# One over the square root in four normalisations: seed and three Newton steps, or one power operation on GpSimd

## The chip, the cores and the metric

The kernel runs on one core of a Trainium2 chip. The metric is the device time in microseconds (us) of one execution; the time before is the median of three runs, 665.9 us (665.06 to 673.15).

## The reference

A transformer block on `src` of 4 x 1024 tokens of 128 values. What matters here is where it normalises: four times per token, each over 128 values.

```python
h = _layernorm(x) * (1 + ca) + sa                  # first:  (x - m) / sqrt(v + eps)
attn = sliding attention over h, 16 heads, window 32
y = _layernorm(h + attn, ln1_g, ln1_b)             # second: (x - mu) * rsqrt(var + EPS) * g + b
y = _layernorm(y + relu(y @ W1 + b1) @ W2 + b2, ln2_g, ln2_b)   # third
x = x + ga * y
h = _layernorm(x) * (1 + cb) + sb                  # fourth
x = x + gb * (mixture of the best 2 of 8 experts(h) + shared expert(h))
```

## The kernel before

The 4096 tokens are 32 tiles of 128, and 8 units `u` of four tiles. A unit's tile is 128 partitions by 4 x 128 values; its statistics are 128 x 4 values each (variance `vn[..., 0]`, one over the root `vn[..., 1]`, minus the mean times that `nmean`).

Five programs, one for each engine, run one list of steps `k` from -22 to 97. At each step each engine does, in the fixed order of its own program, what the dictionaries name for that step: `LN1_A` is the statistics of the first normalisation, `LN1_N` its application, `LN1_B` scale and shift, and so on for LN2 to LN4. Steps -22 to -1 prepare (first normalisation of units 0 and 1, their head layout by way of DRAM, masks and constants built by GpSimd at steps -19, -14 and -11), steps 0 to 63 are the attention with the other work between, and the rest up to 97 is a tail in which the last units go through LN2, the small feed-forward net, LN3, LN4, the gate and the sending of their rows to the experts. `LATE` gives units 5, 6 and 7 steps of their own there. At step `ALIAS` (67) ScalarE, VectorE and GpSimd wait until all 32 attention tiles have been added (`p_att`, L1109), since buffers are used anew from there. After the steps the experts' tiles run (L576 to L594 on TensorE), and then the sum.

A normalisation goes over three engines. VectorE (`stats`, L750 to L760) takes mean and variance, adds EPS and forms the integer seed of one over the root, and tells GpSimd (`v_seed`). GpSimd (`rstd`, L1071 to L1083) refines the seed, forms `nmean` and tells (`p_rstd`) ScalarE (`normalise`, L603; L606), or for units 6 and 7 in LN2 to LN4 VectorE (L762; L765), which apply it. Scale is on VectorE (L775), shift on GpSimd (L1118, L1127, L1133) or VectorE.

Other work in GpSimd's queue that this document names: the sum of attention and input L1109; the lower halves of hidden values L1087 and L1092; the residual L1121; the payload of a unit L1213 and L1216, which TensorE transposes at L512 and for which ScalarE at L717 first waits until the rows sent two units before (`d_sent`) have left; and the indirect DMAs that send rows, L1141, eight for each unit over five steps.

Of the kernel before, what the change touches and what calls it, by code (L numbers as in the profile page):

```python
# [9 lines left out]
I32 = mybir.dt.int32  # L10
ALU = mybir.AluOpType
# [3 lines left out]
P = 128  # L15
# [7 lines left out]
EPS = 1e-5  # L23
# [7 lines left out]
NSC = 16  # L31
# [43 lines left out]
def adaln_block_kernel(nc, src, c_t, wmod, ln1_g, ln1_b, ln2_g, ln2_b, aw1, ab1, aw2, ab2,  # L75
                       gate_t, w1_t, b1_t, w2_t, b2_r, out):
    ctx = ExitStack()
    with ctx:
        def sb(name, shape, dt=F32, stack=ctx):
            return stack.enter_context(nc.sbuf_tensor(name, shape, dt))  # L80

        def sem(name):
            return ctx.enter_context(nc.semaphore(name))

        V, A, T, G, Y = nc.vector, nc.scalar, nc.tensor, nc.gpsimd, nc.sync
# [22 lines left out]
        id16 = sb("id16", [P, P], F16)  # L108
        idb = sb("idb", [P, P], BF16)
        i2 = sb("i2", [64, 32], F16)  # L110
        qm3 = sb("qm3", [96, 3, 4])
        qmask = sb("qmask", [96, 4])
        d32 = sb("d32", [32, 4, 32], BF16)
        smm = sb("smm", [32, 3, 96], BF16)
        stm = sb("stm", [P, 3, F], BF16)
        ones16 = sb("ones16", [1, P], F16)
        st6 = sb("st6", [P, NSC, 4, 6])
        mv = sb("mv", [P, NSC, 4, 2])
        vn = sb("vn", [P, NSC, 4, 3])
        nmean = sb("nmean", [P, NSC, 4])  # L120
        PAY = sb("PAY", [P, 2, 4, 2, ROW], I32)
        RT = sb("RT", [P, 2, 4, 5, 8])
# [9 lines left out]
        codes = sb("codes", [P, 8])  # L132
        eoff = sb("eoff", [P, 8])
        lower = sb("lower", [P, P], BF16)
        onesb = sb("onesb", [P, P], BF16)
# [44 lines left out]
        tri = sb("tri", [1, 8, 8])  # L180
# [24 lines left out]
        ones2 = sb("ones2", [2, P], F16)  # L205
# [18 lines left out]

        c_made = sem("c_made")
        MADE = {name: n + 1 for n, name in enumerate(
            "id qm d32 smm vp one id16 idb i2 stm ones onesb lower tok codes gt iota tri ones2 padr".split())}


        m_full = [sem(f"m_full{i}") for i in range(8)]  # L230
# [8 lines left out]
        s_dve = sem("s_dve")  # L239
# [4 lines left out]
        v_seed = [sem(f"v_seed{i}") for i in range(4)]  # L244
# [3 lines left out]
        s_pool = sem("s_pool")  # L248
# [5 lines left out]
        def bc(v):  # L254
            return v.unsqueeze(1).broadcast_to([P, 4, D])

        def unit(t, u):
            return t[:, 4 * u:4 * u + 4, :]
# [50 lines left out]
        def tile_of(step, part):  # L309
            i = step - LAG[part]  # L310
            return i if 0 <= i < NTL else None
# [429 lines left out]
        def vector_program():  # L741
            count = 0

            def did(ins):
                nonlocal count
                count += 1
                ins.then_inc(s_dve, 1)
                return count

            def stats(ln, slot, view):  # L750
                for i in range(4):
                    z = V.bn_stats(st6[:, slot, i, :], view[:, i, :])
                V.wait_ge(s_dve, did(z))
                for i in range(4):
                    z = V.bn_aggr(mv[:, slot, i, :], st6[:, slot, i, :])
                V.wait_ge(s_dve, did(z))
                va, y = vn[:, slot, :, 0], vn[:, slot, :, 1]
                V.wait_ge(s_dve, did(V.tensor_scalar(va, mv[:, slot, :, 1], EPS, None, ALU.add)))
                V.tensor_scalar(y.bitcast(I32), va.bitcast(I32), -0.5, float(0x5F3759DF), ALU.mult,  # L759
                                ALU.add).then_inc(v_seed[ln], 1)  # L760

            def normalise(ln, slot, u, o, view):  # L762
                V.wait_ge(p_rstd[ln], u + 1)
# [5 lines left out]
            def scaled(ln, u, view, scale):  # L769

                if (ln, u) in normed:
                    V.wait_ge(s_dve, normed[ln, u])
                else:
                    V.wait_ge(a_norm[ln], u + 1)
                return V.tensor_tensor(view, view, scale, ALU.mult)  # L775
# [16 lines left out]
            for k in range(FIRST, LAST + 1):  # L792
                if k == ALIAS:
                    V.wait_ge(p_att, NT)
                for n in QUERIES.get(k, ()):
# [6 lines left out]
                    for h in range(4):  # L802
                        z = V.tensor_scalar(QB[0:96, n % 4, :, :, 32 * h:32 * h + 32], q, qmask[:, h:h + 1], None, ALU.mult)
# [18 lines left out]
                for u in LN3_A.get(k, ()):  # L822
                    Hu = unit(H, u)
                    V.wait_ge(*full("ff2", u))
                    V.tensor_tensor(Hu, bank("ff2", u)[:].rearrange("p (t d) -> p t d", d=D), Hu, ALU.add).then_inc(
                        frees("ff2", u), 1)
                    V.wait_ge(*freed("ff2", u))
                    stats(2, u, Hu)
# [83 lines left out]
                for u in LN1_A.get(k, ()):  # L912
                    V.wait_ge(d_x[u], 16)
                    stats(0, u, unit(X, u))
# [4 lines left out]
                for u in LN2_A.get(k, ()):  # L919
                    V.wait_ge(p_att, 4 * u + 4)  # L920
                    stats(1, 8 + u, unit(H, u))
                for u in LN2_B.get(k, ()):
                    z = scaled(1, u, unit(H, u), bc(rows[:, 0, :]))
# [12 lines left out]
                for u in LN4_B.get(k, ()):  # L936
                    z = scaled(3, u, unit(H, u), bc(MOD[:, u // 2, CB1, :]))
# [58 lines left out]
                if k == -14:  # L996
                    for s in (0, KB - 32):
                        z = V.memset(KS[0:96, :, :, s:s + 32], 0.0)
# [26 lines left out]
            for step in range(NTL + 3):  # L1025
                i = tile_of(step, "first_rest")
# [9 lines left out]
                i = tile_of(step, "send")  # L1036
# [15 lines left out]
        def gpsimd_program():  # L1052
            count = 0

            def did(ins):
                nonlocal count
                count += 1
                ins.then_inc(s_pool, 1)
                return count
# [5 lines left out]
            def zeros_then(t, value=0.0):  # L1065
                G.wait_ge(s_pool, did(G.memset(t, value)))

            def diag(t, base_=0):
                return select(t, ALU.not_equal, 1.0, base_, [[-1, t.shape[-1]]], 1)

            def rstd(ln, slot, u):  # L1071

                va, y, t = vn[:, slot, :, 0], vn[:, slot, :, 1], vn[:, slot, :, 2]
                G.wait_ge(v_seed[ln], u + 1)
                half = did(G.tensor_scalar(va, va, -0.5, None, ALU.mult))  # L1075
                minus = did(G.tensor_scalar(nmean[:, slot], mv[:, slot, :, 0], -1.0, None, ALU.mult))
                for i in range(3):
                    z = did(G.tensor_tensor(t, y, y, ALU.mult))
                    G.wait_ge(s_pool, z)
                    G.wait_ge(s_pool, did(G.tensor_tensor(t, t, va, ALU.mult)))  # L1080
                    G.wait_ge(s_pool, did(G.tensor_scalar(t, t, 1.5, None, ALU.add)))
                    G.wait_ge(s_pool, did(G.tensor_tensor(y, y, t, ALU.mult)))
                G.tensor_tensor(nmean[:, slot], nmean[:, slot], y, ALU.mult).then_inc(p_rstd[ln], 1)  # L1083

            def rest(u, j):
# [3 lines left out]
            def shared_rest(u, j):  # L1089
                rh, rl = hidden(u)  # L1090
                G.wait_ge(*freed("sh1", u, j))
                G.tensor_tensor(rl[:, j, :], r32s[:, j % 2, :], rh[:, j, :], ALU.subtract).then_inc(p_srest, 1)  # L1092

            zeros_then(ident[:])
            diag(ident[:]).then_inc(c_made, 1)
            for k in range(FIRST, LAST + 1):
# [8 lines left out]
                for u in LN3_A.get(k, ()):  # L1105
                    rstd(2, u, u)
# [7 lines left out]
                for u in LN1_A.get(k, ()):  # L1114
                    rstd(0, u, u)
# [6 lines left out]
                for u in LN2_A.get(k, ()):  # L1122
                    rstd(1, 8 + u, u)
# [34 lines left out]
                if k == -14:  # L1158
                    zeros_then(VP[:])
                    for r in range(2):  # L1160
                        vv = VP[:, r].rearrange("p (i hh) c -> p i hh c", hh=2)
                        for hh in range(2):
                            z = G.memset(vv[:, :, hh, 16 * hh + 8:16 * hh + 9], 1.0)
# [19 lines left out]
                if k == 4:  # L1183
# [5 lines left out]
                    for e in range(8):  # L1189
                        G.memset(codes[:, e:e + 1], float(8 - e))  # L1190
                        z = G.memset(eoff[:, e:e + 1], float(e * CAP))
# [16 lines left out]
                for u in PAYLOAD.get(k, ()):  # L1208
# [6 lines left out]
                    half = PAY[:, u % 2].bitcast(F16)  # L1215
# [96 lines left out]
        scalar_program()  # L1312
        vector_program()
        gpsimd_program()
        sync_program()

# [36 lines left out]
```

## Time and profile before

| | |
|---|---|
| median of 3 runs | 665.9 us (665.06 to 673.15) |
| profiled execution | 665.14 us |
| its span, from first to last instruction | 663.6 us |
| granted TensorE clock, mean | 0.842 of full speed |
| busy: TensorE / VectorE / GpSimd / ScalarE | 76% / 70% / 63% / 50% |
| experts' tiles begin, about | 502 us |

The profiled execution took 1.5 us more than its span. Busy shares are means over stages: preparation up to about 56 us, attention up to about 355 us, the tail up to about 500 us, experts and sum after it.

### The profile page before, as it was taken

The numbers are of one execution on the slowest core, as the hardware profiler recorded it, in microseconds if no ns is written. First come the engines' busy times: TensorE is split into PE (matmuls) and PEld (weight loads), VectorE is DVE, ScalarE is ACT, GpSimd is POOL, SyncE is SP. The second block draws the span as 40 slices with busy tenths as digits, with TensorE's granted clock in tenths as the row PEclk, the third lists the DMA queues.
The fourth block names the chain that finished last, engine by engine and source line by source line (L and its number), as shares of the span: only waits on it lengthen the run. The fifth ranks groups of instructions, "written<-read, shape, count | busy, mean of one in ns | idle before, by whom it ended". The sixth has DMA issues, their size and how long they took to land. (4 is left out here: it accounts for less than half of the span.)

```text
span 663.6 us, 17730 instructions
## 1 busy us (share of the span) xinstructions
PE 502.2 (76%) x6259; PEld 335.9 (51%) x6259; DVE 461.8 (70%) x1231; ACT 332.9 (50%) x778; POOL 421.2 (63%) x837
## 2 busy tenths in 40 slices
PE   2379998998989787877874538691876999999900
PEld 1134665565655455545452314450544888888700
DVE  2676785877786876985458376884574788888718
ACT  2104756776885475475664435563623444544300
POOL 4653745577886478485776767776570666666645
PEclk9655997998997799689696767895977999999965
DMA  6222331212120020000000000000032444433159
GB/s 168 81 72 72 98 92 57 82 51 83 32 67 2 1 82 18 2 22 15 14 24 1 24 18 18 17 18 17 25 105 42 85 85 85 91 79 82 37 135 245
DMA packets 69336, 38.86 MB, mean 59 GB/s; under 512 B 37871, under 2 KB 64629, under 8 KB 69252
## 3 DMA queue, kind: packets, MB, share of 16 engines
q1 hardware_dynamic: 64484, 29.25, 17.9%
q0 software_dynamic: 4544, 8.47, 4.2%
q8 instruction: 53, 0.87, 0.6%
q14 instruction: 31, 0.25, 0.1%
q10 hardware_dynamic: 224, 0.02, 0.0%
HBM read 18.59 MB, written 14.76 MB: 50 GB/s over the span
## 5 line engine op out<-in xcount | busy, mean ns | idle before, releaser
L1222 POOL DMA_INDIRECT scr_back<-ysb,XM x78 | 79.3, 1017 | 60.8 <-DVE ysb L1042 46.0
L736 ACT ACTIVATE g<-ps,b1c 128x256 f32<-128x256 f32 x156 | 61.2, 474 | 77.7 <-PE ps L578 73.8
L1022 DVE TENSOR_REDUCE mx<-ps 128x4 f32<-128x384 f32 x128 | 67.3, 551 | 21.9 <-PE ps L388 21.3
L642 ACT ACTIVATE PT<-ps 128x512 f32<-128x512 f32 x128 | 70.3, 595 | 22.1 <-PE ps L347 22.1
L1141 POOL DMA_INDIRECT scr_rows<-PAY,SL x64 | 68.9, 1076 | 15.3 <-issue 14.4
L385 PE MATMUL ps<-smm,d 32*128 32x384 bf16 x128 | 47.4, 371 | 13.5 <-DVE mx L1022 9.8
L1034 DVE TENSOR_TENSOR gl<-g,gh 128x512 f16<-128x512 f32 x78 | 55.7, 714 | 2.7
L591 PE MATMUL ps<-w2c,gh 128*128 x312 | 56.8, 220 | 0.7 <-DVE gl L1034 0.7
L592 PE MATMUL ps<-w2c,gh 128*128 x312 | 56.5, 219 | 0.0
L593 PE MATMUL ps<-w2c,gl 128*128 x312 | 56.5, 219 | 0.0
L1033 DVE CAST gh<-g 128x512 f16<-128x512 f32 x78 | 34.7, 445 | 29.0 <-PE ps L594 20.6
L347 PE MATMUL ps<-QB,KS 97*128 97x256 f16 x256 | 54.4, 297 | 0.0
L344 PE MATMUL ps<-stm,idb 128*128 128x512 bf16 x128 | 54.1, 422 | 0.0
L576 PE MATMUL ps<-xT,w1h 128*128 128x256 f16 x156 | 43.5, 279 | 8.1 <-DMA xT<-scr_rows 7.8
L388 PE MATMUL ps<-KS,QB 96*128 96x96 f16 x512 | 48.8, 225 | 0.0
L669 ACT ACTIVATE VP<-ps 128x64 f32<-128x64 f32 x128 | 21.7, 223 | 52.7 <-PE ps L404 52.7
L365 PE MATMUL ps<-PT,VP 128*32 128x64 f32 x2048 | 46.8, 239 | 1.0 <-ACT VP L669 1.0
L1075 POOL TENSOR_SCALAR vn<-vn 128x4 f32<-128x4 f32 x32 | 8.9, 278 | 56.7 <-DVE vn L759 56.4
L365 PEld LDWEIGHTS ps<-PT,VP 128*32 128x32 f32 x2048 | 35.8, 121 | 16.6 <-issue 13.4
L578 PE MATMUL ps<-xT,w1l 128*128 128x256 f16 x156 | 43.1, 276 | 0.0
L577 PE MATMUL ps<-xT,w1h 128*128 128x256 f16 x156 | 43.1, 276 | 0.0
L388 PEld LDWEIGHTS ps<-KS,QB 96*128 96x128 f16 x512 | 28.2, 104 | 27.0 <-issue 27.0
(230 smaller groups left out, 1526.7 us busy)
## 6 DMA issues: line engine op xcount, KB each, us to landing
stg<-in_w_t SPq DMA_DIRECT2D x18, 256.0 KB, 2.8
KS<-scr_heads SPq DMA_DIRECT2D x24, 128.0 KB, 2.5
QS<-scr_heads SPq DMA_DIRECT2D x24, 128.0 KB, 2.9
X<-in_src SPq DMA_DIRECT2D x8, 256.0 KB, 5.1
H<-scr_back SPq DMA_DIRECT2D x8, 256.0 KB, 4.9
YB<-scr_back SPq DMA_DIRECT2D x8, 256.0 KB, 5.5
out<-X SPq DMA_DIRECT2D x8, 256.0 KB, 3.2
scr_back<-ysb,XM POOLq DMA_INDIRECT x78
```

The costliest lines, as they stand in the source:

```text
L347: t = T.matmul(ST[hf][:, 256 * gg:256 * gg + 256], KS[0:97, g, b % 2, 64 * jb:64 * jb + 128], QB[0:97, n % 4, g, 2 * j:2 * j + 2, :].rearr ...
L365: t = T.matmul(VO[32 * j:32 * j + 32, 64 * r:64 * r + 64].rearrange("p (c q) -> p c q", c=2), VP[:, k % 2, h, :], p, start=(hh == 0), stop ...
L388: t = T.matmul(SM[i][:, 96 * g:96 * g + 96], QB[0:96, n % 4, g, c, :], KS[0:96, g, (u // 2) % 2, 32 * cb:32 * cb + 96], start=False, stop= ...
L591: T.matmul(o, gh[:, i % NG, cs], wh, start=(j == 0), stop=False)
L592: T.matmul(o, gh[:, i % NG, cs], wl, start=False, stop=False)
L593: T.matmul(o, gl[:, i % NG, cs], wh, start=False, stop=False)
L642: A.activation(PT[:, k % 2, hf, :], ST[hf][:], ACT.Exp).then_inc(a_exp, 1)
L736: z = A.activation(g32[:, i % NG, TOKS * j:TOKS * j + TOKS], bank("first", i, half)[:, TOKS * jj:TOKS * jj + TOKS], ACT.Gelu, bias=b1f[:, ...
L1022: V.tensor_reduce(mx[:, n % 2, c, :], SM[c % 2][:, 0:384].rearrange("p (g k) -> p g k", g=4), AX.X, ALU.max).then_inc(v_max, 1)
L1034: V.tensor_tensor(gl[:, i % NG, cs], g32[:, i % NG, cs], gh[:, i % NG, cs], ALU.subtract).then_inc(v_g, 1)
L1141: G.indirect_dma_start(rows_d, bass.IndirectOffsetOnAxis(ap=SL[:, u % 2, c, t:t + 1], axis=0), PAY[:, u % 2, t, c, :], None).then_inc(d_se ...
L1222: G.indirect_dma_start(back_d, bass.IndirectOffsetOnAxis(ap=XM[:, i, c, 1:2], axis=0), ysb[:, i % NY, c, :], None, bounds_check=2 * NT * P ...
```

## The change

In `rstd` the twelve instructions of the three Newton steps and the product with -0.5 go; in their place stands one element-by-element power of two 128 x 4 operands, the variance plus EPS and a tile that holds -0.5. VectorE no longer forms the seed and no longer waits for the sum with EPS before it. The tile `mhalf` is filled once at the start, and its place in the list of things made comes first; `vn` holds two values for each tile where it held three.

```diff
+        mhalf = sb("mhalf", [P, 4])
...
-                va, y = vn[:, slot, :, 0], vn[:, slot, :, 1]
-                V.wait_ge(s_dve, did(V.tensor_scalar(va, mv[:, slot, :, 1], EPS, None, ALU.add)))
-                V.tensor_scalar(y.bitcast(I32), va.bitcast(I32), -0.5, float(0x5F3759DF), ALU.mult,
-                                ALU.add).then_inc(v_seed[ln], 1)
+                V.tensor_scalar(vn[:, slot, :, 0], mv[:, slot, :, 1], EPS, None, ALU.add).then_inc(v_seed[ln], 1)
...
-                va, y, t = vn[:, slot, :, 0], vn[:, slot, :, 1], vn[:, slot, :, 2]
+                y = vn[:, slot, :, 1]
                 G.wait_ge(v_seed[ln], u + 1)
-                half = did(G.tensor_scalar(va, va, -0.5, None, ALU.mult))
                 minus = did(G.tensor_scalar(nmean[:, slot], mv[:, slot, :, 0], -1.0, None, ALU.mult))
-                for i in range(3):
-                    z = did(G.tensor_tensor(t, y, y, ALU.mult))
-                    G.wait_ge(s_pool, z)
-                    G.wait_ge(s_pool, did(G.tensor_tensor(t, t, va, ALU.mult)))
-                    G.wait_ge(s_pool, did(G.tensor_scalar(t, t, 1.5, None, ALU.add)))
-                    G.wait_ge(s_pool, did(G.tensor_tensor(y, y, t, ALU.mult)))
+                G.wait_ge(c_made, MADE["half"])
+                z = did(G.tensor_tensor(y, vn[:, slot, :, 0], mhalf[:], ALU.pow))
+                G.wait_ge(s_pool, max(minus, z))
                 G.tensor_tensor(nmean[:, slot], nmean[:, slot], y, ALU.mult).then_inc(p_rstd[ln], 1)
...
+            G.memset(mhalf[:], -0.5).then_inc(c_made, 1)
             zeros_then(ident[:])
```

## Rows read from the trace of the kernel before

**Rows 1.** The page's head and its busy times (share of the span).

```profile
span 663.6 us, 17730 instructions
...
PE 502.2 (76%) x6259; PEld 335.9 (51%) x6259; DVE 461.8 (70%) x1231; ACT 332.9 (50%) x778; POOL 421.2 (63%) x837
```

**Rows 2.** Busy times by stretch: PE, PEld, DVE, ACT, POOL, then granted clock.

```profile
150.00:200.00 50.00, 45.78 (x670) 28.44 (x669) 39.81 (x122) 37.85 (x96) 40.62 (x95) 0.91 0.21 60
...
365.00:400.00 35.00, 15.34 (x101) 8.04 (x101) 20.20 (x70) 14.27 (x24) 24.98 (x75) 0.70 0.06 20
...
508.00:630.00 122.00, 120.93 (x1445) 102.45 (x1446) 97.00 (x189) 58.04 (x149) 73.82 (x73) 1.00 0.37 76
```

**Rows 3.** The chain that ended last, its start (start, us, what).

```profile
479.12 0.58 ACT r32s L612
```

**Rows 4.** GpSimd in order of time (start, us, instruction): preparation.

```profile
5.75 0.24 POOL L1075 TENSOR_SCALAR vn<-vn 128x4 f32<-128x4 f32 x1 [4.22 <-DVE vn L759]
5.97 0.21 POOL L1076 TENSOR_SCALAR nmean<-mv 128x4 f32<-128x4 f32 x1
6.16 0.19 POOL L1078 TENSOR_TENSOR vn<-vn 128x4 f32<-128x4 f32 x1
6.43 0.26 POOL L1080 TENSOR_TENSOR vn<-vn 128x4 f32<-128x4 f32 x1
...
9.38 0.20 POOL L1082 TENSOR_TENSOR vn<-vn 128x4 f32<-128x4 f32 x1
9.66 0.20 POOL L1083 TENSOR_TENSOR nmean<-nmean,vn 128x4 f32<-128x4 f32 x1
...
13.62 1.25 POOL L1118 TENSOR_TENSOR H<-H,MOD 128x512 f32<-128x512 f32 x1
...
38.74 1.41 POOL L1118 TENSOR_TENSOR H<-H,MOD 128x512 f32<-128x512 f32 x1
```

**Rows 5.** GpSimd by line, over the span (busy us, mean ns).

```profile
L1141 POOL DMA_INDIRECT scr_rows<-PAY,SL x64 | 68.9, 1076 | 15.3 <-issue 14.4
...
L1082 POOL TENSOR_TENSOR vn<-vn 128x4 f32<-128x4 f32 x96 | 21.0, 219 | 8.0
```

**Rows 6.** VectorE in order of time: preparation.

```profile
5.29 0.17 DVE L758 TENSOR_SCALAR vn<-mv 128x4 f32<-128x4 f32 x1
5.49 0.17 DVE L759 TENSOR_SCALAR vn<-vn 128x4 int32<-128x4 int32 x1
...
10.46 0.30 DVE L978 TENSOR_SCALAR MOD<-MOD 128x128 f32<-128x128 f32 x1
11.64 0.90 DVE L775 TENSOR_TENSOR H<-H,MOD 128x512 f32<-128x512 f32 x1 [0.88 <-ACT H L606]
```

**Rows 7.** ScalarE in order of time: its longest wait for `rstd` in attention.

```profile
260.83 1.65 ACT L606 ACTIVATE H<-H,nmean,vn 128x128 f32<-128x128 f32 x4 [4.03 <-POOL nmean L1083]
```

**Rows 8.** VectorE in order of time: tail.

```profile
345.60 0.24 DVE L857 RECIPROCAL rden<-ps 128x16 f32<-128x16 f32 x1
...
367.71 0.87 DVE L752 BATCH_NORM_STATS2 st<-X 128x6 f32<-128x128 f32 x4 [2.74 <-POOL H L1109]
...
381.18 1.21 DVE L765 TENSOR_SCALAR H<-H,vn,nmean 128x128 f32<-128x128 f32 x4 [8.09 <-POOL nmean L1083]
...
397.61 3.88 DVE L765 TENSOR_SCALAR H<-H,vn,nmean 128x128 f32<-128x128 f32 x4 [2.67 <-POOL nmean L1083]
...
417.09 1.14 DVE L765 TENSOR_SCALAR H<-X,vn,nmean 128x128 f32<-128x128 f32 x4 [1.04 <-POOL nmean L1083]
...
447.21 1.21 DVE L765 TENSOR_SCALAR H<-X,vn,nmean 128x128 f32<-128x128 f32 x4 [0.68 <-POOL nmean L1083]
```

**Rows 9.** TensorE in order of time: transposes in the tail.

```profile
401.04 1.01 PE L512 MATMUL ps<-id,PAY 128*128 128x128 f16 x8 [7.28 <-POOL PAY L1216]
...
461.61 1.01 PE L512 MATMUL ps<-id,PAY 128*128 128x128 f16 x8 [14.12 <-POOL PAY L1216]
```

**Rows 10.** ScalarE in order of time: handshake in the tail.

```profile
451.60 0.69 ACT L612 ACTIVATE r32s<-ps,b1c 128x512 f32<-128x512 f32 x1 [3.78 <-POOL rl L1092]
```

More of the change, by code:

```diff
@@ L118, in adaln_block_kernel @@
         mv = sb("mv", [P, NSC, 4, 2])
-        vn = sb("vn", [P, NSC, 4, 3])
+        vn = sb("vn", [P, NSC, 4, 2])
+        mhalf = sb("mhalf", [P, 4])
         nmean = sb("nmean", [P, NSC, 4])
@@ L226, in adaln_block_kernel @@
         MADE = {name: n + 1 for n, name in enumerate(
-            "id qm d32 smm vp one id16 idb i2 stm ones onesb lower tok codes gt iota tri ones2 padr".split())}
+            "half id qm d32 smm vp one id16 idb i2 stm ones onesb lower tok codes gt iota tri ones2 padr".split())}
         m_full = [sem(f"m_full{i}") for i in range(8)]
```

## Prediction

> **What bounds the kernel now.** I began with the page's head and busy times [rows 1]: no engine is full over the span, and GpSimd at 63% is not the busiest, so the averages say nothing about GpSimd's small instructions. The table of stretches comes next [rows 2]. In attention TensorE is busy 45.8 of 50 us, but GpSimd is too with 40.6; in the experts' stage TensorE is busy 120.9 of 122 us at full clock, and nothing in this change runs there; in the tail, 365 to 400 us, TensorE is busy 15.3 of 35 us and GpSimd 25.0, so there the limit is a sequence of waits and not a full engine. The chain of waits that ended last can be followed back only to 479 us [rows 3], after the last normalisation. The tail and the preparation therefore have to be read in the engines' own order of time, looking in brackets for who was waited for [rows 4, 6, 8 to 10]. Two things stand out. In the preparation GpSimd's queue runs almost without a gap from `rstd` through its masks to the shift L1118, for which TensorE's first transposes wait [rows 4]. In the tail VectorE stands idle for `rstd` up to 8.09 us at a time [rows 8], and TensorE for GpSimd's payload 7.28 and 14.12 us [rows 9]. So `rstd` is on the path in the preparation and in the tail, and mostly beside other work in the attention and not present in the experts' stage.
>
> **What goes and what comes, for one normalisation.** Before, from the start of L1075 at 5.75 to the end of L1083 at 9.86 is 4.11 us [rows 4]: fifteen instructions at a spacing of 0.2 to 0.3 us, each waiting for the one before it. After, three are left: L1076, whose successor starts 0.19 us after it; the power, X; and L1083, 0.20 us, which starts 0.08 us after the end of what it waits for (L1082 from 9.38 lasts 0.20, L1083 starts at 9.66). That makes 0.47 + X, say 0.5 + X, and a saving D = 3.6 - X. VectorE loses one instruction and one wait, 0.20 us from start to start [rows 6]. The fill of `mhalf` comes in a stretch in which GpSimd then waits 4.22 us for its first statistics [rows 4], and its wait on `c_made` is long met: both cost nothing. If that cover were gone, it would cost one small fill, once. The other waits on `c_made` move up by one count, in the same order.
>
> **The price X.** No power runs in the trace, so X is bounded from both sides. Below, it can't be cheaper than the same 128x4 shape with one multiplication, 0.22 us [rows 5], so it can't bring more than D = 3.4. Above, the dearest routine that GpSimd runs there for a step of 128 rows is the indirect DMA at 1.08 us [rows 5], giving D = 2.5. I take X = 0.7, between them and nearer to neither, so D = 2.9. Two ways in which X could lie outside are rivals below.
>
> **Preparation.** Unit 0: with `rstd` earlier by 2.9, ScalarE is done 2.9 us earlier, but VectorE reaches L775 only after L978, from 10.46 on, in place of 11.64 [rows 6], a gain of about 0.9. GpSimd's masks, however, start 2.9 us earlier too, and the shift L1118, which now starts at 13.62 behind them, can start when L775 is done, near 11.5: 2.1 us, whatever D is above that. Unit 1: its `rstd` is followed by masks without a gap up to L1118 at 38.74 [rows 4], so all of D passes, 2.9, and the seed's 0.2. Sum 5.2.
>
> **Attention.** TensorE sets the pace. ScalarE waits for `rstd` there four times, the longest 4.03 us [rows 7], and TensorE in turn waits for ScalarE's exponentials. From none to 7 us could come of it; I take 2, since TensorE is 92% busy in the better part of that stage [rows 2]. The other normalisations run on GpSimd while TensorE works, and shortening those brings nothing.
>
> **Tail.** Eight `rstd` remain there. (a) LN2 of unit 6: VectorE soon comes to the reciprocal of an attention tile at 345.60, which needs TensorE's transposition [rows 8]; I count 0.5. (b) LN3 of unit 5: GpSimd goes from it through payload, residual and sends to the last attention sum, for which VectorE and ScalarE wait 2.74 us at `ALIAS` [rows 8]: 2.7. (c, d) LN4 of unit 5 and LN2 of unit 7 stand one behind the other in GpSimd's queue, and VectorE waits 8.09 us for the second: 2 x 2.9 = 5.8. (e) LN3 of unit 6: VectorE waits 2.67 us [rows 8], and the payload behind it in GpSimd's queue keeps TensorE 7.28 us [rows 9]: 2.7. (f) LN4 of unit 6: VectorE itself waits only 1.04 us [rows 8], but the sends of unit 4 are queued behind it, and unit 6's payload waits for these: 2.5. (g) LN3 of unit 7: ScalarE and VectorE are busy with the shared expert almost until it ends; 0.7. (h) LN4 of unit 7: VectorE waits 0.68 us [rows 8], but behind it in GpSimd's queue are a shared-expert half, which holds ScalarE for 3.78 us [rows 10], and unit 5's sends, which hold unit 7's payload and with it TensorE's 14.12 us [rows 9]: 2.7. Sum 17.6. What is late next in (f) to (h) is the exchange of the shared expert between ScalarE, VectorE and GpSimd, which doesn't get shorter.
>
> **A rule that speaks against the change.** First the row: no instruction of `rstd` is dearer at its first use than later; the first L1078 takes 0.19 us and the first L1082 no more than the mean 0.22 [rows 4, 5]. The Trainium skill, GPSIMD Engine Reference, section 2.1 Instruction dispatch, says that the first call of a freshly loaded routine pays about 6 us once, without an instruction that shows it. Nothing in the rows shows such a load; by that rule a power that is not resident would make the first `rstd` longer, not shorter.
>
> **The sum.** 5.2 + 2 + 17.6 = 24.8 us. I take off a quarter, because each site is counted as if its successor were ready, and those of (b) to (h) follow one another through four engines: 18.6. The profiled execution took 665.1 us (span 663.6 and 1.5 around it), which is 0.8 below the median of 665.9; 665.9 - 18.6 = 647.3, so 647. With D = 3.4, all 7 us of the attention and no deduction the sum is near 32 and the time 634; with D = 2.5 and nothing in the attention it is 4.8 + 15.4, less a quarter, 15, so 651.
>
> **Rivals.** (1) The forecast, 636 to 652: 58 in 100. (2) The waits move on: D is right, but VectorE and ScalarE, once released, wait for TensorE and for each other, so that only the preparation and (b) to (d) pass, 5.2 + 8.5 = 13.7 less a quarter, 10 us; or X is near 2, D = 1.6, and all sites bring some 11. Either gives 655 to 656, with a spread of 652 to 668. For it: VectorE's own waits at (f) and (h) are 1.04 and 0.68 us only; against it: the queue of GpSimd, not VectorE, holds TensorE there. 20 in 100. (3) Slower: the power is worked value by value. The indirect DMA's 1.08 us for 128 rows are 8.4 ns a row; 512 values, passed over twice for a logarithm and an exponential, make 8.6 us. Then D is -5.0. The two in the preparation lose 10 us, the eight of the tail, none of them hidden any more, 40, and attention more on top, since GpSimd is 81% busy there already [rows 2]: 715 or above. It decides from X = 3.6, where D changes sign. For it: a power is no single multiplication, and no row shows one; against it: GpSimd's 128x4 instructions treat their 512 values together in 0.2 us [rows 4], and nothing says that this one doesn't. 16 in 100. (4) A one-time load at the first power, which is on the path at 5.75 us [rows 4]: no row shows a load's length. If it eats the whole gain of the preparation, 5.2, what is left is some 13 to 14 us and 652. A load of the length that the page named above states would be an estimate of 6 us, with the same outcome within a microsecond. 6 in 100.
>
> **Chances and range.** A measurement of this kernel can tell about 2%, 13 us, from no change. Faster by over that: 55 of the 58 of the first case, 3 of the second, 3 of the fourth: 0.61. Within it: 3, 16 and 3: 0.22. Slower: 16 of the third and 1 of the second: 0.17. The range 636 to 668 holds nearly all of the first, second and fourth case and leaves out the third.
>
> **What would show it.** In the new trace: the start of L1076 to the end of the last product near 1.2 us in place of 4.1; the power's row at 0.2 to 1.1 us; L1118 near 11.5 and 33.5 us; VectorE's 8.09 us wait down by about 6; TensorE's two waits at L512 shorter or moved forward with the start of the experts' tiles at about 482 us in place of 502; the experts' stage as long as before. A power of more than 3.6 us makes the forecast wrong at once; one of under a microsecond with the experts starting later than about 490 us would say that the waits moved on, and the exchange of the shared expert's halves is where to look.

## The result and the profile after

The changed kernel took 636.3 us (median of 10 runs, 630.99 to 640.1), the kernel before 666.7 us beside it (10 runs, 663.84 to 673.15): 30.4 us less by the medians and a ratio of 0.9527 [0.9485, 0.9568] of the means. The forecast was 18.6 us less. The sign and the places were right; the gain was 1.6 times the forecast. The runs of one kernel differ by some 10 us here, and the rows below are of a run of the changed kernel (e1_all) that took 638.0 us, since the run profiled first took 645.4 us, longer than any of the ten.

The page's head and busy times of the changed kernel, to be laid beside [rows 1]:

```profile
span 636.4 us, 17255 instructions
...
PE 494.0 (78%) x6199; PEld 335.4 (53%) x6259; DVE 456.7 (72%) x1199; ACT 332.8 (52%) x778; POOL 360.8 (57%) x454
```

GpSimd has 383 instructions and 60.4 us of work less, twice the time that the kernel gained: about half of what was saved lay beside other work. What the new operation costs stands in the view of one tile, `vn`, on GpSimd (ns: least, median, most; then first and last start):

```profile
L1075 POOL TENSOR_TENSOR vn<-vn,mhalf x32: 1037/1044/1617, 5.8 to 419.5; 128x4 f32<-128x4 f32 x32
...
who waited for it (us, times):
  ACT H L607: 5.7, 2
  DVE H L763: 5.2, 2
```

So X is 1.04 us, almost the dear bound of 1.08. In the kernel before, ScalarE waited for `rstd` 19.3 us (6 times) and VectorE 17.6 us (6 times). GpSimd in order of time, in the preparation, to be read against [rows 4]:

```profile
5.64 0.23 POOL L1073 TENSOR_SCALAR nmean<-mv 128x4 f32<-128x4 f32 x1 [4.07 <-DVE vn L758]
5.85 1.05 POOL L1075 TENSOR_TENSOR vn<-vn,mhalf 128x4 f32<-128x4 f32 x1
6.97 0.20 POOL L1077 TENSOR_TENSOR nmean<-nmean,vn 128x4 f32<-128x4 f32 x1
...
11.38 1.26 POOL L1113 TENSOR_TENSOR H<-H,MOD 128x512 f32<-128x512 f32 x1 [0.69 <-DVE H L773]
...
32.56 1.42 POOL L1113 TENSOR_TENSOR H<-H,MOD 128x512 f32<-128x512 f32 x1
```

`rstd` runs from 5.64 to 7.17, 1.53 us in place of 4.11: D is 2.58, not 2.9. The first power is as long as the median. The shift (L1113, before L1118) comes at 11.38 and 32.56 in place of 13.62 and 38.74. In the tail, the last product of each `rstd` on GpSimd (and the start of the fifth, with its wait), from the last attention sum (L1109, L1104 after) to the last sending of rows (L1141, L1136), is the ledger of the change. First the kernel before:

```profile
367.22 0.46 POOL L1109 TENSOR_TENSOR H<-H,atile 128x128 f32<-128x128 f32 x1
...
374.38 0.20 POOL L1083 TENSOR_TENSOR nmean<-nmean,vn 128x4 f32<-128x4 f32 x1
...
380.95 0.20 POOL L1083 TENSOR_TENSOR nmean<-nmean,vn 128x4 f32<-128x4 f32 x1
...
397.37 0.20 POOL L1083 TENSOR_TENSOR nmean<-nmean,vn 128x4 f32<-128x4 f32 x1
...
416.79 0.20 POOL L1083 TENSOR_TENSOR nmean<-nmean,vn 128x4 f32<-128x4 f32 x1
...
428.90 0.23 POOL L1075 TENSOR_SCALAR vn<-vn 128x4 f32<-128x4 f32 x1 [0.39 <-DVE vn L759]
...
433.57 0.20 POOL L1083 TENSOR_TENSOR nmean<-nmean,vn 128x4 f32<-128x4 f32 x1
...
446.97 0.20 POOL L1083 TENSOR_TENSOR nmean<-nmean,vn 128x4 f32<-128x4 f32 x1
...
495.93 0.97 POOL L1141 DMA_INDIRECT scr_rows<-PAY,SL  x1 [0.30 <-issue]
```

Then the changed kernel:

```profile
354.53 0.46 POOL L1104 TENSOR_TENSOR H<-H,atile 128x128 f32<-128x128 f32 x1
...
359.33 0.20 POOL L1077 TENSOR_TENSOR nmean<-nmean,vn 128x4 f32<-128x4 f32 x1
...
363.42 0.20 POOL L1077 TENSOR_TENSOR nmean<-nmean,vn 128x4 f32<-128x4 f32 x1
...
376.74 0.56 POOL L1077 TENSOR_TENSOR nmean<-nmean,vn 128x4 f32<-128x4 f32 x1
...
392.66 0.20 POOL L1077 TENSOR_TENSOR nmean<-nmean,vn 128x4 f32<-128x4 f32 x1
...
407.92 0.23 POOL L1073 TENSOR_SCALAR nmean<-mv 128x4 f32<-128x4 f32 x1 [3.89 <-DVE vn L758]
...
409.25 0.20 POOL L1077 TENSOR_TENSOR nmean<-nmean,vn 128x4 f32<-128x4 f32 x1
...
420.64 0.20 POOL L1077 TENSOR_TENSOR nmean<-nmean,vn 128x4 f32<-128x4 f32 x1
...
468.73 0.96 POOL L1136 DMA_INDIRECT scr_rows<-PAY,SL  x1 [0.30 <-issue]
```

Taking each list from its own first row, the lead of the changed kernel grows to 2.36, 4.84, 7.94, 11.44, 11.63 and 13.64 us at the six `rstd`, and is 14.51 at the last sending. One site's gain is given back on the way: at the start of the fifth `rstd`, (g), the lead is only 8.29, since GpSimd now waits 3.89 us for VectorE's statistics there where it waited 0.39; the shorter (g) then makes it good. VectorE, whose waits of 8.09, 2.67, 1.04 and 0.68 us stand in [rows 8], now waits for `rstd` there once. Its applications of LN2 of unit 7, LN3 and LN4 of unit 6, and LN4 of unit 7, in order of time:

```profile
363.65 1.23 DVE L763 TENSOR_SCALAR H<-H,vn,nmean 128x128 f32<-128x128 f32 x4 [3.54 <-POOL nmean L1077]
377.34 3.90 DVE L763 TENSOR_SCALAR H<-H,vn,nmean 128x128 f32<-128x128 f32 x4
395.17 1.99 DVE L763 TENSOR_SCALAR H<-X,vn,nmean 128x128 f32<-128x128 f32 x4
...
423.10 2.29 DVE L763 TENSOR_SCALAR H<-X,vn,nmean 128x128 f32<-128x128 f32 x4
```

The stages by their marks (first weight load for the scores on TensorE, last attention sum, last sending of rows, end of the span), in us; the forecast's terms are those before its deduction:

| stage | before | changed | gain | forecast |
|---|---|---|---|---|
| preparation | 56.4 | 50.6 | 5.8 | 5.2 |
| attention, with sites (a) and (b) | 310.8 | 303.9 | 6.9 | 2 + 3.2 |
| tail, sites (c) to (h) | 128.7 | 114.2 | 14.5 | 14.4 |
| last sending to end of span | 167.7 | 167.7 | 0.0 | 0 |
| span | 663.6 | 636.4 | 27.2 | 24.8 |

The other 3.3 us of the 30.4 are the profiled runs themselves: that of before lies 1.6 below its median of 666.7, that of the changed kernel 1.7 above 636.3.

### The profile page after: what moved, and what is told of

Its sections match the earlier page's. It is cut to its first block and busy times, and to the rows that moved or that the text cites. A ratio compares the mean times of both kernels' runs of the same rounds, so it can differ in the third digit from the quotient of the medians.

```text
span 643.8 us, 17315 instructions
## 1 busy us (share of the span) xinstructions
PE 505.9 (79%) x6259; PEld 337.2 (52%) x6259; DVE 456.7 (71%) x1199; ACT 333.0 (52%) x778; POOL 361.8 (56%) x454
## 5 line engine op out<-in xcount | busy, mean ns | idle before, releaser
L1136 POOL DMA_INDIRECT scr_rows<-PAY,SL x64 | 68.2, 1066 | 15.5 <-issue 15.5
L594 PE MATMUL ps<-w2c,gl 128*128 x312 | 56.4, 219 | 0.0
L593 PE MATMUL ps<-w2c,gh 128*128 x312 | 56.4, 219 | 0.0
L1104 POOL TENSOR_TENSOR H<-H,atile 128x128 f32<-128x128 f32 x32 | 18.2, 568 | 55.2 <-DVE atile L858 55.2
```

Of the source, the lines that this page charges most:

```text
L593: T.matmul(o, gh[:, i % NG, cs], wl, start=False, stop=False)
L594: T.matmul(o, gl[:, i % NG, cs], wh, start=False, stop=False)
L1136: G.indirect_dma_start(rows_d, bass.IndirectOffsetOnAxis(ap=SL[:, u % 2, c, t:t + 1], axis=0), PAY[:, u % 2, t, c, :], None).then_inc(d_se ...
```

## The experiments

Each time is a median beside that of the kernel before in the same set of runs (667.0, 665.8, 666.7 and 665.5 us in the four sets). e1_all and e1b_all are the changed kernel itself.

> The changed kernel once more, for a profile and a time beside the others. Theory A (the walk of the prediction, with the measured power of 1.04 us in place of 0.7: D = 2.5): preparation 4 us, attention 2, tail 16 to 17, so 22 to 24 us faster than before. Theory B (the attention stage gives about 10 us, which the prediction put at 2): 30 to 32 us faster, and the profile shows the last attention tile some 12 us or more earlier than in the kernel before, of which only 4 are there when attention begins.

e1_all took 637.7 us (631.34 to 645.08), ratio 0.9539 [0.9498, 0.9579]. That is the time of theory B, and the last attention sum comes 12.7 us earlier (367.22 and 354.53); but 5.8 of these are there when the attention begins, where theory B had 4.

**The parts by themselves.** A function of the normalisation and the unit decides whether it has the power or the seed and Newton's steps; e2_prep has the power in the first normalisation of units 0 and 1, e4_tail in the eight `rstd` (a) to (h), e3_attention in the 22 between.

```diff
+def POWER(ln, u):
+    return ln == 0 and u < 2                          # e2_prep
+    return (ln == 1 and u > 5) or (ln > 1 and u > 4)  # e4_tail; e3_attention: neither
...
+                if POWER(ln, u):
+                    z = did(G.tensor_tensor(y, va, mhalf[:], ALU.pow))
+                else:
+                    for i in range(3):
...
```

> The power only in LN1 of units 0 and 1, the Newton steps everywhere else. Theory A: 4 to 5 us faster than before. Theory B: the same 4 to 5 us. Theory C (an earlier or later start of attention moves the whole stage against TensorE's clock, so that a shift is worth more or less than itself): anything but 4 to 5, by over 3 us.

> The power only in the 22 normalisations between the preparation and the tail (LN1 of units 2 to 7, LN2 of 0 to 5, LN3 and LN4 of 0 to 4). Theory A: 0 to 3 us faster than before, as these lie beside TensorE's work. Theory B: 8 to 12 us faster.

> The power only in the eight normalisations of the tail (LN2 of units 6 and 7, LN3 and LN4 of 5 to 7). Theory A: 16 to 17 us faster than before without the deduction of a quarter, 12 to 13 with it. Theory B: the same; if the tail gives 20 or more, the sum of its sites was too small and B is not needed.

e2_prep took 658.9 us, 0.9893 [0.9858, 0.9928]; e3_attention 657.4 us, 0.9862 [0.9819, 0.9904]; e4_tail 646.7 us, 0.9695 [0.9662, 0.9728]. So the power in the eight `rstd` of the tail is worth 20 us of timed gain, where the forecast had 17.6 less a quarter; 1.6 of these lie in the preparation (below). The gains of e2_prep and e3_attention are 7 and 9 us, above the 4 to 5 and 0 to 3 that the prediction's walk gave them. The tail's length shows its part without the noise of the attention. GpSimd's last attention sum and last sending of e4_tail, in the views of the tiles `atile` and `scr_rows`:

```profile
L1124 POOL TENSOR_TENSOR H<-H,atile x32: 446/456/929, 71.8 to 364.7; 128x128 f32<-128x128 f32 x32
...
L1156 POOL DMA_INDIRECT scr_rows<-PAY,SL x64: 954/1012/1500, 237.1 to 478.5; - x64
```

From 364.7 to 478.5 are 113.8 us, where e2_prep and e3_attention, with Newton's steps in the whole tail, kept 127.6 and 127.3. By the ratios of the set the parts sum to 36.6 us and the whole gave 30.7. One reason is a small thing that none of them was to have. In the preparation of the kernel before, GpSimd stands idle for 0.52 us before one of its masks, and two small masks take 1.73 us:

```profile
25.30 0.29 POOL L1062 TENSOR_SCALAR_AFFINE_SELECT id<-id 128x128 f16<-128x128 f16 x1 [0.52 <-POOL id L1066]
...
26.39 1.73 POOL L1062 TENSOR_SCALAR_AFFINE_SELECT i<-i 64x32 f16<-64x32 f16 x2
```

The same in e3_attention, which has Newton's steps there too:

```profile
24.98 0.29 POOL L1070 TENSOR_SCALAR_AFFINE_SELECT id<-id 128x128 f16<-128x128 f16 x1
...
26.07 0.55 POOL L1070 TENSOR_SCALAR_AFFINE_SELECT i<-i 64x32 f16<-64x32 f16 x2
...
37.30 1.26 POOL L1133 TENSOR_TENSOR H<-H,MOD 128x512 f32<-128x512 f32 x1
```

The shift is at 37.30 without any power before it (38.74 in the kernel before, 37.2 to 37.4 in e4_tail, e7_queue and e10_pair as well). So 1.4 us of the preparation's gain belong to this lost time and not to the power, and every part that was timed alone got them: counted once, the parts give 33.8, and what is left to 30.7 is within the intervals. The power's own share is 37.30 - 32.56 = 4.7 us.

**Two sites, and two others.** e10_pair has the power only at (c) and (d), e7_queue only at (f) and (h), each with the function above and run once.

```diff
+def POWER(ln, u):
+    return (ln == 3 and u == 5) or (ln == 1 and u == 7)  # e10_pair
+    return ln == 3 and u > 5                             # e7_queue
```

> The power only in LN4 of unit 5 and LN2 of unit 7, sites (c) and (d) of the prediction, which stand one behind the other in GpSimd's queue; Newton everywhere else. By the walk 2 x 2.5 = 5 us less between the last attention sum and the last row sent (128.7 us before); with the prediction's deduction 3.8; if VectorE only changes what it waits for, under 2.

> The power only in LN4 of units 6 and 7, sites (f) and (h) of the prediction; Newton everywhere else. If GpSimd's queue carries them to TensorE, as the prediction has it: 2 x 2.5, less a little, 4.5 to 5 us less between the last attention sum and the last row sent (128.7 us before). If only VectorE's own waits count (1.04 and 0.68 us, the second rival): 1.7 us less.

e10_pair took 658.7 us and e7_queue 661.4. Their last attention sums and last sendings, e10_pair first:

```profile
L1124 POOL TENSOR_TENSOR H<-H,atile x32: 448/457/921, 71.5 to 367.7; 128x128 f32<-128x128 f32 x32
...
L1156 POOL DMA_INDIRECT scr_rows<-PAY,SL x64: 954/1021/1738, 239.7 to 490.5; - x64
```

Then e7_queue:

```profile
L1124 POOL TENSOR_TENSOR H<-H,atile x32: 446/458/939, 72.2 to 366.0; 128x128 f32<-128x128 f32 x32
...
L1156 POOL DMA_INDIRECT scr_rows<-PAY,SL x64: 954/1000/1351, 238.4 to 491.5; - x64
```

That is 122.8 and 125.5 us of tail. Five profiles with Newton's steps in the whole tail have 127.3 to 128.7, so (c) and (d) bring 4.5 to 5.9 us by themselves, nearly all that they save. (f) and (h) bring 1.8 to 3.2, less than the expectation's 4.5 to 5, and the length alone does not set this apart from the 1.7 us that VectorE itself waited there [rows 8]. The ledger of e7_queue does. From the last attention sum, its (f) ends 3.4 to 3.8 us earlier than in the five, its (g) no earlier at all, and its (h) 2.7 to 3.0 earlier. At (g) GpSimd waits for VectorE, as in the changed kernel:

```profile
427.95 0.25 POOL L1089 TENSOR_SCALAR vn<-vn 128x4 f32<-128x4 f32 x1 [4.10 <-DVE vn L767]
```

So (f) by itself brings nothing past (g), and (h) passes on most of what it saves.

**The power twice.** e8_twice computes each power two times.

```diff
                 z = did(G.tensor_tensor(y, vn[:, slot, :, 0], mhalf[:], ALU.pow))
                 G.wait_ge(s_pool, max(minus, z))
+                G.wait_ge(s_pool, did(G.tensor_tensor(y, vn[:, slot, :, 0], mhalf[:], ALU.pow)))
```

> The changed kernel with the power done twice, one after the other, in all 32: 1.1 us more for each. Walk of the prediction without its deduction: the second unit of the preparation and the first beyond its slack of 0.7 us, 1.5; the tail 0.5 + 1 + 2.2 + 1.1 + 1.1 + 0 + 1.1, about 7; little in attention: 8 to 9 us slower than the changed kernel. With the deduction of a quarter 6 to 7. If attention passes it on too, 11 to 13.

It took 645.3 us, 0.9636 [0.9577, 0.9695], 7.6 more than e1_all, which was timed in another set, and 6.5 more by the two ratios. The tail's two marks:

```profile
L1105 POOL TENSOR_TENSOR H<-H,atile x32: 448/458/925, 72.4 to 360.8; 128x128 f32<-128x128 f32 x32
...
L1137 POOL DMA_INDIRECT scr_rows<-PAY,SL x64: 954/1006/1379, 239.7 to 480.3; - x64
```

119.5 us, 5.3 longer than e1_all's 114.2. Six more powers of 1.1 us are 6.6, so some five of six still pass on all that they are given. This speaks for `rstd` still being on the path in most of the tail, and against waits that had moved to another engine.

**VectorE's seed, and work put back.** e5_seed lets VectorE form the seed, with its wait, into a place that nobody reads; e6_padded lets GpSimd do nine small multiplications after it has told the others, in the 22 normalisations between.

```diff
+                V.wait_ge(s_dve, did(V.tensor_scalar(va, mv[:, slot, :, 1], EPS, None, ALU.add)))
+                V.tensor_scalar(seed.bitcast(I32), va.bitcast(I32), -0.5, float(0x5F3759DF), ALU.mult, ...
...
+                    for i in range(9):
+                        G.wait_ge(s_pool, did(G.tensor_tensor(pad[:], mhalf[:], mhalf[:], ALU.mult)))
```

> The changed kernel, but VectorE still waits for the sum with EPS and forms the seed (into a column that nothing reads) before it signals: VectorE's part of the change undone in all 32. Walk of the prediction: 0.2 us for each of some nine that are on the path and little in attention, so 2 to 3 us slower than the changed kernel (some 28 faster than before). If the gain in attention is VectorE's relieved queue (22 times 0.2 us), the loss is 5 to 7 us and the profile's attention stage is longer than the changed kernel's by about 4.

> The changed kernel, but after the signal to ScalarE nine small multiplications on a scratch tile stand in GpSimd's queue in each of the 22 normalisations of the attention stage, about 2.5 us of queue. If attention gains because ScalarE gets its scale earlier: as the changed kernel within 2 us. If it gains because GpSimd's queue is freed (attention sums, halves of hidden values, residual earlier): 6 to 9 us slower than the changed kernel, attention as long as in the kernel with the power in the tail alone (309 us from its first scores to its last attention sum, against 303).

e5_seed took 641.6 us, 0.9606 [0.9553, 0.966], with a tail of 114.3 us; e6_padded 641.5 us, 0.9642 [0.959, 0.9694], with 115.4. The tail keeps its gain, to 0.1 and 1.2 us. The attention, on which the expectations turned, is 310.0 and 305.3 us long, against 303.9, 307.5 and 309.0 in three profiles of the changed kernel; e5_seed's is of a run of 645.3 us. Each is some 4 us slower than e1_all as a whole, but their intervals overlap with that of the changed kernel (e1b_all, below), whose own medians are 636.3, 637.7 and 639.4 in three sets. What VectorE's seed and GpSimd's room in the attention are worth stays open below that size.

**A shorter `rstd` still.** e9_short has the product with minus one on VectorE, and where VectorE applies the normalisation it subtracts the mean and multiplies, so that GpSimd tells it directly behind the power.

```diff
+                if ln == 0 or norm_on_scalar(slot % 8):
+                    V.tensor_scalar(nmean[:, slot], mv[:, slot, :, 0], -1.0, None, ALU.mult).then_inc(v_minus[ln], 1)
...
+                z = G.tensor_tensor(y, vn[:, slot, :, 0], mhalf[:], ALU.pow)
+                if ln and not norm_on_scalar(u):
+                    z.then_inc(p_rstd[ln], 1)
```

> A version shorter still: minus the mean is formed by VectorE before its signal, so GpSimd begins with the power; and where VectorE applies the normalisation (LN2 to LN4 of units 6 and 7) it subtracts the mean and multiplies by one over the root, so GpSimd signals right behind the power. 0.2 us less for ScalarE's 26, 0.5 less for VectorE's six, against 0.1 to 0.2 more on VectorE. By the walk: six sites of the tail save 2 to 2.5 us, preparation 0.2: 2 to 3 us faster than the changed kernel, so about 32 to 33 faster than before; none if VectorE's extra instruction lies on the path.

> The changed kernel beside the shorter version, on the same chip: 30 us faster than before, as measured.

e9_short took 634.2 us, 0.9502 [0.9457, 0.9547], and e1b_all in the same set 639.4 us, 0.9567 [0.9511, 0.9623]. The intervals overlap, and the tail is 114.2 us in both. At (h) e9_short still leads by some 2 us, counted from the last attention sum; at the payload behind it 0.7 are left, and none at the last sending. On the way GpSimd waits for ScalarE's half of the hidden values, 3.32 us where it waited 1.38 in e1_all:

```profile
421.38 1.15 POOL L1092 TENSOR_TENSOR rl<-r32s,rh 128x512 f16<-128x512 f32 x1 [3.32 <-ACT rh L615]
```

So here the waits do move on, to the exchange that the prediction named as late next. It is the fastest version that was run, but its lead over the changed kernel is not shown.

**TensorE kept busy.** In the attention the changed kernel gained more than was forecast, and TensorE's granted clock differs there from run to run. e11_before_fill2 and e12_after_fill2 are the kernel before and the changed one with two more 128x512 products on TensorE in each step of the attention, 126 in all, that nobody reads; e13_before_fill4 and e14_after_fill4 have four a step and were run once each.

```diff
+                if k:
+                    bk = take("fill", k)
+                    for i in range(2):
+                        t = T.matmul(bk[:], idb[:], stm[:, 0, :], start=True, stop=True)
...
```

> The kernel before, with two extra 128x512 matmuls into a bank of the ring (read by nobody) ahead of the values of each attention step, 63 steps. At full clock they are 0.43 us a step, 27 us if none of it fell into a wait. Theory clock: time at 1.2 GHz in attention falls well under 79 us, so the stage is longer by clearly less than 27 us. Theory no clock: the time at 1.2 GHz stays near 79 us and the stage gets some 20 us longer.

> The changed kernel with the same extra matmuls. Theory clock: against the filled kernel before, attention (first scores to last attention sum) is 2 us shorter, and in all it is 4.6 + 14.5 + 2 = 21 to 22 us faster. Theory no clock (the shorter normalisations themselves are worth 5 to 10 us in attention): 27 to 31 us faster than the filled kernel before, as without the filling.

> The kernel before with four extra matmuls a step, one look: the time at 1.2 GHz in attention lower still than with two, the stage longer by their time.

> The changed kernel with four, one look. Theory clock: the stage within 2 us of the kernel before with four. Theory no clock: 5 to 8 us shorter.

They took 679.9 us, 1.0219 [1.0179, 1.0259]; 656.2 us, 0.9851 [0.9822, 0.988]; 695.4 and 671.8 us. With the fill, the change is worth 23.8 us (two) and 23.5 us (four) in place of some 30; the expectations had 21 to 22 for the clock and 27 to 31 without it. Busy times over the attention, by stretch (PE, PEld, DVE, ACT, POOL, granted clock), of the kernel before:

```profile
56.40:367.20 310.80, 266.13 (x3906) 165.56 (x3905) 225.96 (x679) 196.44 (x504) 205.44 (x488) 0.87 0.14 42
```

Of the changed kernel, e1_all:

```profile
50.60:354.50 303.90, 257.73 (x3847) 164.23 (x3905) 222.28 (x656) 196.46 (x504) 164.29 (x212) 0.89 0.15 42
```

Of e11_before_fill2:

```profile
56.80:382.80 326.00, 288.22 (x4035) 168.05 (x4031) 222.87 (x679) 196.40 (x504) 206.15 (x489) 0.90 0.14 40
```

Of e12_after_fill2:

```profile
51.00:369.70 318.70, 281.94 (x4033) 165.24 (x4031) 220.99 (x656) 195.61 (x504) 164.62 (x212) 0.93 0.14 41
```

Two of the added products, one behind the other in e11_before_fill2:

```profile
203.05 0.60 PE L398 MATMUL ps<-stm,idb 128*128 128x512 bf16 x2
```

One record is 0.38 us long, so the second adds 0.22, and the 126 are some 28 us of work at this clock. Read in stretches of 8 us, the granted clock times the length of the stage gives what it would last at full clock if TensorE paced all of it; twice the rest is the time at the lower level, 1.2 GHz. For these four: 271.4 and 78.9 us; 269.7 and 68.4; 294.5 and 63.1; 295.9 and 45.7. With four products: 320.5 and 40.4 before, 318.7 and 36.8 changed, the stage being 340.7 and 337.1 us long. So some 28 us of added TensorE work made the attention of the kernel before only 15.2 us longer: 23.1 more at full clock, less half of the 15.8 us by which the time at 1.2 GHz fell. The gain in the attention is 6.9 us without the fill, 1.7 of it at full clock; with two products 7.3, none of it at full clock; and with four, where little time at 1.2 GHz is left in either kernel, 3.6, of which 1.8 is. The 3.6 lie between the 2 and the 5 to 8 of the two theories. The fill also takes up time in which TensorE was idle (44.7 us of the stage before, 37.8 with two products, 34.0 with four), and a shorter `rstd` could be worth less for that reason alone. No run sets the two apart.

## Why the prediction was wrong in size

**The step that failed is the deduction:** "I take off a quarter, because each site is counted as if its successor were ready, and those of (b) to (h) follow one another through four engines". It took off 6.2 us that the runs gave. Without it the sum is 24.8, and the forecast would have been 641. The terms of the sites had already taken off what is late next: 14.4 for (c) to (h), where six times 2.9 are 17.4. The runs show this loss once. These six `rstd`, each from its first instruction to the end of its last, are 17.6 us shorter on GpSimd (4.63 us as a mean before, 1.69 changed), and 14.5 arrive at the last sending (13.1 to 14.5 against the five tails with Newton's steps). e4_tail and e10_pair show the same with other sites: 13.5 to 14.9 and 4.5 to 5.9 us arrive. The quarter counted the loss a second time. The preparation passed on 4.7 of 5.2. Of the 5.6 us that the sum without the deduction still lacks, 2.3 lie in the preparation and the attention of the two profiles, and 3.3 between the profiled runs and their medians.

**The price.** X was put at 0.7 "nearer to neither"; it is 1.04, at the dear end. This took 0.3 from each site. What made up for it in the tail is that Newton's steps were longer there than the 4.11 us of [rows 4]: 4.63 as a mean, and 5.32 at (f), from L1075 at 411.67 to the end of the product at 416.99. So D is 2.94 there, the 2.9 of the forecast, by luck: two errors cancel. Some of the small instructions were three times as long while VectorE ran products with two inputs beside them, as GpSimd and VectorE of the kernel before show in order of time:

```profile
412.88 0.69 DVE L783 TENSOR_TENSOR rl<-r,rh 128x512 f16<-128x512 f32 x1 [2.87 <-ACT rh L613]
412.95 0.69 POOL L1082 TENSOR_TENSOR vn<-vn 128x4 f32<-128x4 f32 x1
...
415.36 0.69 DVE L873 TENSOR_TENSOR X<-X,tg 128x512 f32<-128x512 f32 x1
415.45 0.67 POOL L1080 TENSOR_TENSOR vn<-vn 128x4 f32<-128x4 f32 x1
```

The Trainium skill, GPSIMD Engine Reference, section 1. Specifications, says that GpSimd's access to SBUF is shared with VectorE and contends with such instructions; these rows agree. The power is open to it as well (1.62 us at most), but it is one instruction and not twelve.

**Site by site**, forecast and then the growth of the lead in the ledger: (c, d) 5.8, 4.84; (e) 2.7, 3.10; (f) 2.5, 3.50; (g) 0.7, 0.19; (h) 2.7, 2.01, and 0.87 more by the last sending. The sum of (f) and (g) is right by luck. By the ledger and e7_queue (f)'s gain is lost, to VectorE's statistics ahead of (g), and (g), put at 0.7, makes it good with its own 3.3. That VectorE's short wait at (h) understates what the queue behind it gives was right; for (f) it was not.

**The attention.** "I take 2, since TensorE is 92% busy". Five profiles with the power in the attention (e1_all, e1b_all, e3_attention, e6_padded, e9_short) are 299.7 to 307.5 us long there (mean 304.1), five with Newton's steps in all or nearly all of it 309.9 to 312.6 (mean 311.1). At full clock the means are 269.8 and 271.6: the 2 us that were forecast. The other 5 are half of what the time at 1.2 GHz is shorter by, 69 against 79 us. With three more profiles that have the power there, of runs of 645 us and above, the mean is 306.1, and the time at 1.2 GHz 73. The forecast had no such term. ScalarE's four waits for `rstd` [rows 7], 8.3 us, are gone in e1_all and e3_attention, and TensorE's waits for ScalarE's output there fall from 17.7 to 12.8 and 14.4 us. Of (a) and (b), for which it had 3.2, e4_tail shows 1.5 at most (309.9 against a mean of 311.4 of the four others, which lie 1.8 apart). That the clock's share is an effect of the change is supported by the fills and by the two means, but not settled: within the changed kernel the time at 1.2 GHz goes from 68.4 to 83.4 us (three profiles), and with two products a step the two kernels still differ in it by 17 us. Over all runs the granted clock is 0.848 in e3_attention and 0.837 in the kernel before beside it, but 0.844 in e2_prep, which leaves the attention as it was. What in a shorter `rstd` would keep TensorE at its higher level was not found; e5_seed and e6_padded, made for this, came out inside the scatter.

**The rest.** Not foreseen at all were the 1.4 us that GpSimd lost among its masks. The rivals: the waits moved on at (f) only (2), the power is not worked value by value (3), and no first use is dearer than the median (4): the first power took 1.05 us, and its `rstd` 1.53. The Trainium skill, GPSIMD Engine Reference, section 2.1 Instruction dispatch, has about 6 us for the first call of a freshly loaded routine; no such cost is seen here. Most lines named as signs came out: L1118 at 11.4 and 32.6 for 11.5 and 33.5, the experts' stage as long as before, and its first products at 474.8 for 482. `rstd` is 1.5 us long for 1.2, and VectorE's wait of 8.09 is down by 4.55 for 6. TensorE's two waits for the payload, 7.28 and 14.12 us [rows 9], in the changed kernel, in order of time:

```profile
380.78 0.89 PE L513 MATMUL ps<-id,PAY 128*128 128x128 f16 x8 [3.39 <-POOL PAY L1211]
...
435.08 1.01 PE L513 MATMUL ps<-id,PAY 128*128 128x128 f16 x8 [10.95 <-POOL PAY L1211]
```

Both waits are shorter, by 3.9 and 3.2 us, and their ends lie 20.3 and 26.5 us earlier in the span.

## What to carry to other kernels

Take what is late next off once, at the site where a row names the engine that will be late; a general deduction on top of it counts the loss twice. Here the row was GpSimd's 3.89 us wait for VectorE at (g). Read a queue by the engine's own marks, from the last event before the stage to the last one in it; that number was 113.8 to 115.4 us in the nine profiles with one power at each `rstd` of the tail, where the changed kernel's time alone scattered by 14. And price an unknown small operation on GpSimd by the dear end of its bounds when the forecast's size hangs on it.

## What the runs showed of the hardware

A power of two 128x4 fp32 operands on GpSimd takes 1.04 us, five times a multiplication of that shape (0.20 to 0.22), and 1.01 when done a second time directly behind; the first of the kernel, 1.05, shows no extra cost.

The kernel's time goes with TensorE's clock from run to run: one run of the changed kernel with a mean granted clock of 0.849 took 645.4 us, another with 0.874 took 631.0 us. In the attention, adding TensorE work that nobody reads raised the granted clock from 0.87 to 0.90 in the kernel before, and some 28 us of that work made the stage 15.2 us longer.

GpSimd can lose time among instructions of its own in a place that moves when the program around it changes by a few instructions. In the kernel before it is idle for 0.52 us ahead of 25.30, and the two masks at 26.39 take 1.73 us; in e3_attention the same masks have no such gap and take 0.55, and in e1_all a gap of 0.51 us stands at 27.01. The cause was not looked for.
